# Nine more TensorE warm-up matmuls around the first transposes of a fused GNN kernel on eight cores

**Profiler page.** The page is one execution under the profiler, slowest core; times in us unless marked ns, Lnnn a source line. Parts: engine busy times, 40 slices in busy tenths (PEclk is TensorE's granted clock), DMA queues, the critical chain, the costliest instruction groups (busy, mean ns, idle before and its releaser), DMA issues.

```text
span 85.8 us, 1802 instructions; the slowest of 8 cores (83.7 to 85.8 us)
## 1 busy us (share of the span) xinstructions
PE 75.9 (88%) x572; PEld 71.6 (83%) x572; DVE 67.3 (78%) x206; ACT 58.7 (68%) x165; POOL 57.9 (67%) x88
## 2 busy tenths in 40 slices
PE   5861499999999999999999999999999997598870
PEld 5720476989899999999999999999999996597760
DVE  0322776587999779988998899878989898999890
ACT  6003541789888878998899889976876868475800
POOL 3120566279882999498699886789576697899400
PEclk9999555899999999999999999999999999999995
DMA  1949999100000000000000000000000000000033
GB/s 31 218 126 288 268 335 315 73 0 0 0 8 4 0 0 4 8 0 0 4 0 0 0 8 0 0 0 0 0 0 8 4 0 0 0 0 4 0 111 134
DMA packets 2889, 4.18 MB, mean 49 GB/s; under 512 B 320, under 2 KB 1600, under 8 KB 2880
## 3 DMA queue, kind: packets, MB, share of 16 engines
q1 hardware_dynamic: 2880, 4.07, 17.1%
HBM read 3.55 MB, written 0.52 MB: 47 GB/s over the span
## 4 chain that ended last, share of the span: by engine, by line
PE 75%; DVE 9%; DMA 7%; SPq 2%; issue 1%; POOL 1%; ACT 0%; DVEq 0%
DMA adjs<-adj 7%; PE ps_p L243 6%; PE ps_p L250 6%; PE ps_r L195 6%; PE ps_r L198 6%; PE ps_r L194 6%; PE ps_z L195 5%; PE ps_z L194 5%; PE ps_z L198 5%; PE ps_t L230 5%; PE ps_hn L213 3%; PE ps_hn L194 3%; PE ps_hn L195 3%; PE ps_hn L198 3%; PE ps_in L198 3%; PE ps_in L194 3%
## 5 line engine op out<-in xcount | busy, mean ns | idle before, releaser
L900 POOL TENSOR_TENSOR h_lo<-h,h_hi 128x256 fp32r<-128x256 f32 x16 | 11.8, 740 | 9.4 <-ACT h_hi L475 9.2
L910 POOL TENSOR_TENSOR zh<-z_g,h 128x256 f32<-128x256 f32 x20 | 15.2, 760 | 1.1 <-ACT z_g L465 0.9
L459 ACT ACTIVATE r_g<-ps_r,b_rz 128x256 f32<-128x256 f32 x20 | 9.5, 475 | 3.6 <-PE ps_r L198 3.4
L453 ACT ACTIVATE p_hi<-ps_p 128x256 fp32r<-128x256 f32 x20 | 7.7, 385 | 4.2 <-PE ps_p L250 4.2
L243 PE MATMUL ps_p<-edge,n_hi 128*128 128x256 f32 x40 | 8.4, 293 | 2.4 <-DVE edge L620 2.4
L662 DVE TENSOR_TENSOR h<-zh,ps_in 128x256 f32<-128x256 f32 x20 | 8.4, 420 | 2.4 <-POOL zh L910 1.8
L471 ACT ACTIVATE ps_in<-ps_in,wr 128x256 f32<-128x256 f32 x20 | 9.0, 450 | 1.9 <-DVE ps_in L649 1.4
L641 DVE SCALAR_TENSOR_TENSOR rhn<-ps_hn,wr,r_g 128x256 f32<-128x256 f32 x20 | 9.5, 477 | 0.2 <-ACT r_g L459 0.2
L465 ACT ACTIVATE z_g<-ps_z,b_rz 128x256 f32<-128x256 f32 x20 | 9.4, 472 | 0.0
L655 DVE SCALAR_TENSOR_TENSOR ps_in<-z_g,ps_in 128x256 f32<-128x256 f32 x20 | 8.4, 421 | 1.2 <-ACT ps_in L471 1.2
L230 PE MATMUL ps_t<-ident,h 128*128 128x128 f32 x40 | 7.9, 279 | 1.2 <-DVE h L602 1.2
(11 more groups left out here) (150 smaller groups left out, 282.1 us busy)
## 6 DMA issues: line engine op xcount, KB each, us to landing
adjs<-adj SPq DMA_DIRECT2D x4, 256.0 KB, 7.3
adjts<-adj_t SPq DMA_DIRECT2D x4, 256.0 KB, 7.6
xs<-x SPq DMA_DIRECT2D x4, 128.0 KB, 5.3
out<-y SPq DMA_DIRECT2D x4, 128.0 KB, 1.7
wf<-w_first SPq DMA_DIRECT2D x1, 256.0 KB, 3.2
wm<-w_rest SPq DMA_DIRECT2D x1, 256.0 KB, 6.5
wt<-w_tail SPq DMA_DIRECT2D x1, 196.0 KB, 7.6
wr<-w_recur SPq DMA_DIRECT2D x1, 195.0 KB, 5.7
```

Source lines behind the costliest of these rows:

```text
L459: nc.scalar.activation(r_g[s % 2][:], ps_r[:, 0:N], ACT.Sigmoid, bias=b_rz[:, 0:1]).then_inc(r_done, 1)
L900: nc.gpsimd.tensor_tensor(h_lo[graph[s]][:], h[graph[s]][:], h_hi[graph[s]][:].bitcast(F32), ALU.subtract).then_inc(h_lo_done, 1)
L910: nc.gpsimd.tensor_tensor(zh[s % 2][:], z_g[s % 2][:], h[graph[s]][:], ALU.mult).then_inc(zh_done, 1)
```

**Timings so far.**

| what | value |
|---|---|
| time, median of 2 runs (range) | 87.83 us (87.75 to 87.91) |
| profiled execution: its own time / span of the slowest core (core 3) | 88.37 us / 85.8 us |
| spans of the 8 cores | 85.1, 83.9, 83.7, 85.8, 85.6, 83.8, 84.3, 85.3 us |
| core 3: PE, DVE, ACT, POOL busy | 88%, 78%, 68%, 67% |
| core 3: granted clock in 5 to 8 / 8 to 10 / 10 to 12 / 12 to 14 / 14 to 16 us | 1.00 / 0.73 / 0.50 / 0.50 / 0.56 |
| core 3: PE busy in 28 to 40 us | 12.00 of 12.00 us |
| `aggregate(1)` begins, core 1 / core 4 / core 3 | 14.06 / 15.90 / 16.10 us |
| core 1: interval between gate matmuls before / after 12.0 us | 0.21 / 0.12 us |

**Reference program.**

```python
h = relu(layernorm(x))
A = (adj != 0)
for l in range(5):                       # gated graph layer
    m = h @ weight[l]
    agg = einsum('bij,bid->bjd', A, m)
    gi, gh = agg @ w_ih.T + b_ih, h @ w_hh.T + b_hh
    r, z = sigmoid(i_r + h_r), sigmoid(i_z + h_z)
    n = tanh(i_n + r * h_n)
    h = (1 - z) * n + z * h
x = x + h * mask
h = relu(layernorm(x))
x = x + (D^-1/2 adj D^-1/2) @ (h @ w_conv) + bias   # graph convolution
```

**Change tried.** Four more matmuls of the constant tile are issued between `unite(0)` and `transposes(0)`, five more between `transposes(0)` and `aggregate(0)`. They write `ps_p`, wait for nothing, and nothing else is changed.

```diff
@@ -363,7 +363,9 @@
             pe.wait_ge(warm_ready, 1)
             warm_up(6)
             unite(0)
+            warm_up(4)
             transposes(0)
+            warm_up(5)
             aggregate(0)
             unite(1)
             for s in range(FIRST):
```

**Forecast.** The prediction took TensorE's waits and then its slow clock at the start as the bound, with TensorE full behind. The slowest core's 1.7 us gain gave 87.83 - 1.7 = 86.1 us, range 85.4 to 87.5.

**Effect.** Change in run time: -1.0%.

The kernel takes 86.86 us (median of 17 runs) where the one before takes 87.74 us (16 runs): ratio 0.9895, 95% interval 0.9862 to 0.9928, 0.9 us less. In the profiled executions it is 87.47 against 88.37 us, also 0.9 less.

What follows compares the result with a forecast made beforehand.

Steps and rivals of the forecast that it cites:

- What bounds the kernel there: Around `unite(0)` and `transposes(0)` on core 3: TensorE idles 0.45, 1.16 and 2.40 us, then runs slowly; behind, it is full.
- The clock falls after the last gap: On core 3, after the 2.40 us gap: granted clock falls to 0.50, 1.2 GHz, until about 15.8 us.
- Four matmuls cost about 1.7 us at the slow rate and five 2.1: Added matmuls around `transposes(0)`: 1.7 and 2.1 us slow, 1.0 and 1.2 fast, against gaps of 1.16 and 2.40.
- The matmuls fit into the gaps: Before `aggregate(0)`: on core 3 they fit before 9.82 us; with late weights it starts up to a microsecond late.
- VectorE's low part of graph 1: `n_lo` of graph 1, ready only at 13.9 us, moves `aggregate(1)` from 16.10 to about 14.1, gaining 2.0 us on core 3.
- The slowest core ends at 84.0 to 84.2 us: At the end of the cores' spans: slowest core at 84.0 to 84.2 us instead of 85.8, 1.7 us less.
- The way to the other side: Late-weight cores: added matmuls stay slow, push `transposes(0)` and `aggregate(0)` back 1.8 us; about 89.6 us; slower by over 2%: 0.05.

**Why the prediction was right in direction and range, and too large in its gain.**

The main cause: the nine added matmuls let TensorE do its first 6 us of real work at 2.4 GHz instead of 1.2 GHz. In the profile before, on the slowest core, twelve warm-up instructions were followed by little work; the granted clock was 0.73 between 8 and 10 us and 0.50 between 10 and 14, and from the first aggregate to the second passed 6.28 us. Of the four latest cores two had lost the clock in this way and two had not yet reached the fast rate. With the nine it stayed at 1.00 there, and on the slowest core the same stretch took 4.24 us. The second aggregate began at 13.40 to 14.00 us on the eight cores, before at 14.06 to 16.10. Behind it TensorE is full (12.00 of 12.00 us busy between 28 and 40), so the lead lasts: VectorE's last step on the output in the chain that ended last began at the latest at 81.56 us instead of 83.02.

The experiments hold that up. The nine matmuls put in front of the first unite, with the gap before the first aggregate left open, gave the same gain (ratio 0.9879); only one core there lost its clock, to 0.50 between 12 and 14 us behind a gap of 2.69 us, and that core ended last, at 85.0 us where the other seven ended at 83.7 to 84.1. The five matmuls alone had the gain too (0.9861 and 0.9835).

The other executions agree, as far as the span and mean clock of each core tell. In 26 executions of the kernel before, on two chips, 79 of 208 core spans had a mean granted clock of 0.961 or less (the two cores that lost the clock in the profile had 0.960 and 0.950), with a median span of 84.9 us; the 102 at 0.997 or more had a median of 84.25. With the nine, in 21 executions on two chips, none of 168 was below 0.98.

The page "TensorE: Matmul & The Clock Gate" of the Trainium skill, Part 1, says that throttled is the default state and that activity releases it. This trace agrees: with no warm-up matmul the first aggregate takes 0.76 to 0.77 us on all eight cores, with the nine 0.47 to 0.49.

Step by step:

- *What bounds the kernel there: waits, then a slow clock; behind it TensorE is full.* Right, as above.
- *The clock falls after the last gap.* It fell inside that gap: its mean of 0.73 between 8 and 10 us on the slowest core means that it was at 0.50 from about 8.9 us on, while the first aggregate began at 9.82. The cost behind it is the same.
- *Four matmuls cost about 1.7 us at the slow rate and five 2.1, because twelve instructions took 2.93.* That quotient gives 1.95 and 2.44, so the two figures don't follow from it, but they are near what was measured from start to start: on a core still slow the four held TensorE for 1.71 us (6.37 to 8.08), and the five, on a slow core of the kernel with them alone, for 2.00 (7.42 to 9.42).
- *The matmuls fit into the gaps on a core that is fast early, and push the first aggregate back by up to a microsecond where the weights land late.* Right. On four cores they ended before the edges were ready. On the other four the aggregate followed on them directly; with the 0.14 us that pass elsewhere between the edges' end and the aggregate's start, it was 0.0, 0.1, 0.35 and 1.0 us late (edges ready at 9.66, 9.48, 9.44 and 8.73, aggregate at 9.81, 9.71, 9.93 and 9.84). The clock rose in the middle of the added matmuls (the four took 1.74 us on a late core, the five behind them 1.28, busy times of the trace), and all four cores made the time good: their second aggregates began at 13.40 to 13.82 us.
- *Then VectorE's low part of graph 1 sets the second aggregate at about 14.1 us.* The size was right (13.4 to 14.0), the limit named was not quite. On the slowest core TensorE waited 0.53 us ahead of the transposes of graph 1, for the normalised state that VectorE finished at 12.93 us, behind the edges of graph 1, which had waited for their load.
- *The slowest core ends at 84.0 to 84.2 us, 1.7 us less than before.* This is the term that was mis-sized; 0.9 us was measured, 1.0 on another chip (86.38 against 87.40 us). Both ends of the difference were off. First, 85.8 us was the slowest core of a profiled execution that took 88.37 us, 0.6 above the median of 87.74, but the difference was taken from the median; on the other chip the slowest span of the kernel before had a median of 85.1 us over 15 executions. Second, the median of the eight spans did come to 84.3 us over 16 executions of the new kernel, but the median of the slowest was 84.9 (84.4 over 5 on the other chip): eight cores don't end together only because they start alike. So where both kernels ran on one chip, the slowest span shrank by 0.7 us and not by 1.7. Some 0.3 us more came from where the prediction had nothing: the time beyond the slowest span had a median of 2.15 us before and 1.9 with the nine. No profile explains that part, and that it brought the time closer to the forecast was luck. In the profiled execution the calculation's end moved by 1.46 us (83.02 to 81.56), near the predicted 1.7, and 1.4 us came back behind it: on two cores the issue of one store took 1.84 and 1.67 us instead of 0.34, and those two cores ended at 85.7 and 85.4. That this is what held up the slowest core in the other executions too is argued, not shown; a second profile of the same kernel, at 86.17 us, has four cores with an issue of 0.79 to 1.01 us and no core beyond 84.1 us.
- *The way to the other side: the clock doesn't rise during the added matmuls.* It didn't happen in either profile of the changed kernel: all sixteen first aggregates took 0.47 to 0.49 us, the fast figure.

The change also adds more than its gain needs. On one chip, side by side, all nine took 86.38 us (86.30 without their one run of 94.18) and the five alone 85.88, with ratios to the kernel before of 0.9883 (0.9835 to 0.9931) and 0.9835 (0.9789 to 0.9881). The gain does not need the four extra; whether they cost 0.4 us, and by what, stays open, as the two profiles show no later second aggregate with them.

**What to carry to other kernels.**

On several cores the slowest counts, and a start that waits for loads has a different clock on each: read the first microseconds of all cores, not those of one. Warm-up matmuls pay if they stand so that TensorE is fast when the long work begins or soon after; here five in the last gap gave the gain, and six at the very start with gaps behind them were 0.6% slower than none, for a reason that isn't shown. A gain read from one profile is to be taken off the time of that same execution, and the spread between cores stays when the cause of part of it is gone. Compare the slowest spans of many executions beside the times: here they show that a part of the gain, and by the medians all that the kernel without warm-up gained, lies outside the cores' spans.

**Not expected of the hardware.**

- The recorded granted clock reads 1.00 from the start, also where matmuls run at 1.2 GHz and have never been faster: in the kernel before, core 4 shows 1.00 between 10 and 14 us, though its gate matmuls stand 0.21 us apart there (0.12 later). A fall is recorded, a first rise isn't seen; the durations tell.
- The length of TensorE's gap before the first aggregate did not decide alone. At gaps of 1.55, 1.76, 2.08 and even 2.80 us the granted clock stayed at 1.00, on cores that ran at the fast rate before and behind them. In gaps of 2.40 and 2.62 us, on two cores of the kernel before, it fell to 0.50 before the gap was over; behind gaps of 2.69 and 3.66 us, and once behind one of only 1.42 us, it fell when TensorE had resumed its work 0.8 to 1.6 us before.
- A kernel with no warm-up matmul at all had ratio 0.9942 (0.9908 to 0.9977) to the one with six.
- The issue of one 128 KB store took 1.84 us instead of 0.34 on one core and 1.67 on another, in the same execution; smaller delays, to 1.04 us, stand in the five other profiles with added matmuls and in neither of the two without.
